# A two-layer graph network: every sixteenth iteration one gather of 128 rows moves from GpSimd to single-row loads of the sync engine

### Which function is being tuned?

```python
h_s = s @ lin1_ws * a * _inv(S_IN)                   # per node, 64 scalars
h_v = jnp.einsum('nci,cd->ndi', v, lin1_wv) * ...    # per node, 32 vectors
w = jax.nn.silu(edge_scalars @ fc_w1 ...) @ fc_w2    # per edge
es = h_s[edge_src]; ev = h_v[edge_src]               # the gather
mid = products of w, es, ev and edge_attr
agg = jax.ops.segment_sum(mid, edge_dst, num_segments=n)
o = agg @ lin2 ...
x = _layernorm(x + o)                                # then layer 1 in the same manner
```

### What was edited?

In each layer iterations 16, 32, ..., 96 have their last gather (`q = Q - 1`, `h = 1`) left out. The sync engine loads that tile's 128 indices into one partition (`far_idx`), and in the 15 iterations ahead reads them one by one into a register and issues a DMA of one row each into `far_rows`. In the sixteenth it copies the block into `rows[:, Q - 1, 1]`, and GpSimd waits for that copy ahead of its other gather of this group, which then raises the semaphore for both. The loops of the two engines are unrolled accordingly.

```diff
+FAR = 16
...
+    n_far = max(0, n_iter - 4) // FAR
...
+        far_rows = sb("far_rows", [P, D])
+        far_idx = sb("far_idx", [1, 2 * P], I32)
...
+            def far_list(k):
+                c = k % 2 * P
+                sp.dma_start(far_idx[:, c:c + P],
+                             ins["src"][FAR * (k + 1)][:, 2 * Q - 1:2 * Q].rearrange("p o -> o p"),
+                             allow_slow_non_contiguous=True).then_inc(far_listed, 16)
+
+            def far_fetch(i):
+                k, j = divmod(i - 1, FAR)
+                if k >= n_far:
+                    return
+                if j == FAR - 1:
+                    hold(sp, e.far[k], 16 * P)
+                    hold(sp, e.prod, i * Q)
+                    sp.dma_start(rows[:, Q - 1, 1], far_rows[:]).then_inc(e.far_copied, 16)
+                    return
+                if j == 0:
+                    hold(sp, far_listed, 16 * (l * n_far + k + 1))
+                    if k + 1 < n_far:
+                        far_list(k + 1)
+                for p in range(P * j // (FAR - 1), P * (j + 1) // (FAR - 1)):
+                    c = k % 2 * P + p
+                    node = sp.value_load(far_idx[0:1, c:c + 1], min_val=0, max_val=n_nodes - 1)
+                    sp.dma_start(far_rows[p:p + 1], h_dram[l][bass.ds(node, 1)]).then_inc(e.far[k], 16)
...
                 for i in range(1, n_iter - 1):
                     body(i, (i + 1) % 2)
                     if nodes_at(i, 6) is not None:
                         store1(nodes_at(i, 6))
+                    far_fetch(i)
             else:
-                body(1, 0)
-                with sp.Fori(2, n_iter - 2, 2) as i:
-                    body(i, 1)
-                    body(i + 1, 0)
+                for i in range(1, n_iter - 1):
+                    body(i, (i + 1) % 2)
+                    far_fetch(i)
...
-            def body(i, par):
+            def body(i, par, far=None):
                 hold(pool, e.index[par], 8 * i + 16 - 8 * par)
                 for q in groups(i):
                     hold(pool, e.prod, i * Q + q - Q + 1)
-                    for h in range(2):
+                    whole = far is None or q < Q - 1
+                    if not whole:
+                        hold(pool, e.far_copied, far)
+                    for h in range(2 if whole else 1):
                         pool.indirect_dma_start(
                             out=rows[:, q, h], out_offset=None, in_=h_dram[l][0:n_nodes],
                             in_offset=bass.IndirectOffsetOnAxis(ap=idx[:, par, 2 * q + h:2 * q + h + 1], axis=0),
-                        ).then_inc(e.rows[q], 16)
-
-            looped2(pool, n_iter, body)
+                        ).then_inc(e.rows[q], 16 if whole else 32)
+            body(0, 0)
+            if n_far:
+                with pool.Fori(0, n_far) as k:
+                    for j in range(FAR):
+                        body(k * FAR + (j + 1), (j + 1) % 2, far=k * 16 + 16 if j == FAR - 1 else None)
...
```

More of the change, by code:

```diff
@@ L291, in gnn_kernel @@
         cells_cleared = sem("cells_cleared")
+        far_listed = sem("far_listed")
         n1_tile = sem("n1_tile")
@@ L499, in __init__ @@
                 self.added = sem(f"e{n}_added")
+                self.far_copied = sem(f"e{n}_far_copied")
+                self.far = [sem(f"e{n}_far{k}") for k in range(n_far)]
                 self.window = sem(f"e{n}_window")
@@ L535, in edge_loads @@
                 features(0)
+                if n_far:
+                    far_list(0)
                 return
@@ L564, in body @@
                             in_offset=bass.IndirectOffsetOnAxis(ap=idx[:, par, 2 * q + h:2 * q + h + 1], axis=0),
-                        ).then_inc(e.rows[q], 16)
-            looped2(pool, n_iter, body)
+                        ).then_inc(e.rows[q], 16 if whole else 32)
+            body(0, 0)
+            if n_far:
+                with pool.Fori(0, n_far) as k:
+                    for j in range(FAR):
+                        body(k * FAR + (j + 1), (j + 1) % 2, far=k * 16 + 16 if j == FAR - 1 else None)
+            if n_iter - 3 > 1 + FAR * n_far:
+                with pool.Fori(1 + FAR * n_far, n_iter - 3, 2) as i:
+                    body(i, 1)
+                    body(i + 1, 0)
+            for i in range(1 + FAR * n_far + (n_iter - 3 - FAR * n_far) // 2 * 2, n_iter):
+                body(i, i % 2)
         def edge_silu(act, l, layer):
@@ L1263, in _ @@
                 sp.dma_start(step_rows(h_dram[0])[j], h0_slots[j % 2]).then_inc(n0_stored[j % 2], 16)
+            for p in range(2):
+                hold(sp, n0_stored[p], 16 * ((n_steps + 1 - p) // 2))
             edge_loads(sp, 0, 1)
@@ L1284, in _ @@
                 sp.dma_start(h_dram[1][t * P:t * P + rows_of(t)], own_cell(t).h).then_inc(late_stored, 16)
+            for p in range(2):
+                hold(sp, g_stored[p], 16 * ((early + 1 - p) // 2))
+            hold(sp, late_stored, 16 * n_late)
             edge_loads(sp, 1, 1)
```

### Where does the old version spend its time?

How to read it: one execution, slowest core, us unless ns; L and a number is a source line. 1 busy time by engine, 2 the same in 40 slices (tenths; PEclk the granted TensorE clock), 3 DMA queues, 4 the chain that set the end, 5 groups by cost and what they waited for, 6 DMA issues and landing times.

```text
span 2120.0 us, 43018 instructions
## 1 busy us (share of the span) xinstructions
PE 1887.8 (89%) x11181; PEld 1151.1 (54%) x11181; DVE 1380.9 (65%) x4732; ACT 610.0 (29%) x1405; POOL 1537.7 (73%) x1646
## 2 busy tenths in 40 slices
PE   5998889899889988988979998999988999899987
PEld 4454555455445544544546565656555655565554
DVE  5677777777777777777745655565555556556555
ACT  5234233333333333333322222222222222222222
POOL 1777777777777777777637777777777777777775
PEclk9999999999999999999977898798998899989898
DMA  5333333333333333333322222222222222222223
GB/s 173 93 95 95 94 98 93 94 93 97 95 94 93 98 94 94 97 96 93 87 76 70 71 71 69 67 70 72 70 70 70 71 71 70 71 71 68 70 72 83
DMA packets 141855, 179.46 MB, mean 85 GB/s; under 512 B 60517, under 2 KB 99941, under 8 KB 141450
## 3 DMA queue, kind: packets, MB, share of 16 engines
q0 software_dynamic: 77376, 132.16, 25.7%
q1 hardware_dynamic: 63162, 41.80, 7.2%
q10 hardware_dynamic: 1168, 3.64, 0.5%
HBM read 169.39 MB, written 7.95 MB: 84 GB/s over the span
## 4 chain that ended last, share of the span: by engine, by line
issue 21%; DMA 20%; DVE 17%; PE 16%; POOL 16%; DVEq 2%; SPq 1%; POOLq 1%; ACT 0%
DMA rows<-h_rows,idx 19%; POOL rows L562 16%; DVE prod L1011 9%; DVE prod L1007 4%; PE ps L702 4%; PE ps L708 2%; PE ps L717 2%; PE ps L672 2%; PE ps L893 1%; PE ps L907 1%; PE ps L698 1%; PE ps L897 1%; DVEq L1020 1%; DMA edge_in<-in_edge 1%; PE ps L670 1%
## 5 line engine op out<-in xcount | busy, mean ns | idle before, releaser
L562 POOL DMA_INDIRECT rows<-h_rows,idx x1612 | 1531.4, 950 | 566.6 <-issue 437.5
L576 ACT ACTIVATE hidden<-ps 128x128 f32<-128x128 f32 (+1 forms) x808 | 244.8, 329 | 1284.4 <-PE ps L673 504.6
L1007 DVE TENSOR_TENSOR prod<-ps,rows 128x256 f32<-128x256 f32 x806 | 338.1, 419 | 371.2 <-DMA rows<-h_rows,idx 139.5
L1011 DVE TENSOR_TENSOR prod<-ps,rows 128x288 f32<-128x288 f32 (+1 forms) x1612 | 572.7, 396 | 0.0
L717 PE MATMUL ps<-sel,part 128*128 128x96 f32 (+2 forms) x2828 | 403.2, 273 | 64.9 <-DVE acc L1024 56.2
L717 PEld LDWEIGHTS ps<-sel,part 128*128 128x128 f32 (+2 forms) x2828 | 350.9, 182 | 174.9 <-ACT part L583 90.9
L702 PE MATMUL ps<-weights,hidden 128*128 128x192 f32 x1612 | 418.3, 388 | 28.1 <-DVE prod L1011 25.5
L702 PEld LDWEIGHTS ps<-weights,hidden 128*128 128x128 f32 x1612 | 288.8, 213 | 169.1 <-ACT hidden L576 82.7
L708 PE MATMUL ps<-prod,whot 128*32 128x416 f32 (+1 forms) x3232 | 367.5, 530 | 0.2 <-issue 0.2
L1024 DVE TENSOR_TENSOR acc<-acc,ps 128x256 f32 (+1 forms) x404 | 155.4, 385 | 248.6 <-issue 209.7
L698 PE MATMUL ps<-weights,hidden 64*128 64x224 f32 x1612 | 269.8, 411 | 16.6 <-DVE prod L1011 12.7
(11 more groups left out here) (162 smaller groups left out, 1029.8 us busy)
## 6 DMA issues: line engine op xcount, KB each, us to landing
edge_in<-in_edge SPq DMA_DIRECT2D x101, 256.0 KB
rows<-h_rows,idx POOLq DMA_INDIRECT x1612
edge_in<-in_edge SPq DMA_DIRECT2D x202, 20.0 KB
h_rows<-h_out SPq DMA_DIRECT2D x46, 80.0 KB, 1.6
idx<-in_src SPq DMA_DIRECT2D x202, 4.0 KB
h_rows<-h_out SPq DMA_DIRECT2D x5, 400.0 KB, 4.5
attr<-in_attr ACTq DMA_DIRECT2D x1, 1616.0 KB, 11.8
out<-acc SPq DMA_DIRECT2D x4, 400.0 KB, 3.8
```

Source lines behind the costliest of these rows:

```text
L562: pool.indirect_dma_start(out=rows[:, q, h], out_offset=None, in_=h_dram[l][0:n_nodes], in_offset=bass.IndirectOffsetOnAxis(ap=idx[:, par, ...
L576: act.activation(hidden[:, q * wide:(q + 1) * wide], hid_ps[:, q * wide:(q + 1) * wide], ACT.Silu, scale=scale).then_inc(e.hidden, 1)
L1007: dve.tensor_tensor(prod[:, q, :, 0:2 * S].rearrange("p h (k c) -> p h k c", k=2), w[:, :, 0:2 * S].rearrange("p h (k c) -> p h k c", k=2) ...
L1011: ins_ = dve.tensor_tensor(prod[:, q, h, 2 * S:layer.pn].rearrange("p (k i c) -> p k i c", k=layer.k, i=3), spread(w[:, h, 2 * S:layer.wn] ...
```

### What were the times without the change?

| | |
|---|---|
| time, median of 3 | 2119.65 us |
| profiled execution: its own time / span | 2121.86 us / 2120.0 us |
| TensorE busy | 1887.8 us (89%) |
| VectorE busy | 1380.9 us (65%) |
| GpSimd busy | 1537.7 us (73%) |
| ScalarE busy | 610.0 us (29%) |
| chain that ended last, by line | row DMAs 19%, gather issue on GpSimd 16%, products 13% |
| granted TensorE clock, mean | 0.92 |

### What happened to the run time?

New time over old: 1.3385, so slower.

The kernel with the change took 2835.56 us (median of 4 runs, 2828.07 to 2844.70) beside 2118.22 us before (median of 4): 1.3385 times as long, 95% interval 1.3357 to 1.3414, or 717 us more. The profiled execution has a span of 2842.9 us. GpSimd and VectorE have no more work than before: GpSimd is busy 1519.8 us (1537.7 before), VectorE 1382.5 (1380.9). What was added lies on the sync engine, which the busy times do not count. TensorE is busy longer, 2130.8 us (1887.8), at a mean granted clock of 0.785 (0.920).

The account below looks back on a forecast made before the run. The prediction took GpSimd's gathers to pace the kernel, with added sync-engine row fetches overrunning the slack: 2119.65 - 15 + 92 = about 2197 us. It predicted 2195 us, 8 times in 10 between 2103 and 2340 us.

Parts of the forecast that it names:

- Its mechanism: Row fetches on the sync engine stand between index load and next feature load, delaying TensorE's mix in a two-iteration loop.
- the time per row: On the sync engine, one row's value load and DMA issue with computed address: put at about 0.9 us.
- the slack of each layer: Room before delayed features hold up GpSimd: 6 us in the second layer, more in the first, without a figure.
- the gain: On GpSimd, twelve gathers left out, at 1.25 us each: 15 us at most.
- 20 and 72: Predicted loss in us: perhaps 20 in the first layer, 72 in the second (0.8 us over 90 iterations).
- 7.6 us for the rows: Sync engine's time per iteration for 8.5 single-row fetches at about 0.9 us, ahead of the next feature load.
- the prediction's own rule: Fetch time beyond the 6 us slack lengthens each iteration by half, as the loop spans two; counted over 90 iterations.
- The 6 us of that iteration: Second layer: from products' end, about 1.1 us after radial matmuls at 1507.36, to GpSimd asking for the buffer at 1514.80.
- hardly a wait for the copy: The row block is copied where the iteration seemed to have time enough, so GpSimd should hardly wait there.
- The strongest way to the other side: Rows under 0.7 us each on the sync engine keep features inside 6 us of slack: about 2105 us; faster had 0.28.

### Why was the prediction wrong?

The prediction put the time at 2195 us and the range up to 2340 us; it was 2835.56 us. Its mechanism was right: the rows fetched one by one on the sync engine stand between the index load and the feature load, and lie in a loop of two iterations through TensorE, VectorE and GpSimd. What failed are terms of its sum, all to the same side: the time per row, the slack of each layer, and the gain. By the mean distance of index loads, over some 97 iterations, the loss was about 395 us in the first layer and 329 us in the second, where the sum had 20 and 72.

**The main cause.** In 90 iterations of each layer the sync engine spends 10.6 us (8.5 rows at 1.24 us) ahead of the features that TensorE's next mix needs. With the same number of single-row DMAs, 1536, but constant addresses and no value loads, at 0.29 us a row, the kernel took 2163.56 us in place of 2835.56, so it is the engine's time per row and not the traffic. With all loads and DMAs kept but moved behind the features it took 2541.39 us: 294 us of the loss come from their place in the loop. What is then left, a period of about 12.2 us, is the sync engine's own total time, 10.6 us for the rows and some 1.6 us for its other loads. This is a second limit that the prediction did not name: at its 7.6 us for the rows the engine would have needed 9.2 us, less than the 10.05 us of an iteration before.

**The time per row: predicted 0.9 us, measured 1.24 us.** The prediction took VectorE's idle time ahead of its own value load (0.52 us) and added a DMA issue. In the trace after, the read takes 0.49 us and the issue 0.26, so the two parts that it named were about right; missed was another 0.5 us per row: register operations and a check between the two (0.15, 0.02, 0.04 and 0.03 us), and 0.25 us of gaps between these pieces. 8.5 rows so take 10.6 us and not 7.6. By the prediction's own rule, half of what exceeds 6 us over 90 iterations, that alone turns the second layer's 72 us into 207.

**The slack: predicted 6 us and more in the first layer, measured 3.5 us in the second and 2.7 in the first.** With half of the rows fetched one by one (5.3 us) the mean distance of index loads grew from 10.05 to 11.39 us in the first layer and from 10.08 to 10.95 in the second, and with all (10.6 us) to 14.13 and 13.47, half a microsecond for each microsecond of fetches, and the lines lead back to those two slacks. The prediction read its 6 us from one iteration in which TensorE had waited only 1.14 us for its features. In the second layer after, TensorE had waited 5.58 us for its features when it began the mix at 2006.50, and the radial matmuls that free GpSimd's buffer ended at 2011.38, 4.9 us later, where it was 2.9 us before. It is no single case: over the 32 iterations of the second layer after in which the mix had waited over 4 us the mean was 4.86 us, and over all 101 iterations before it was 3.13 us. The granted clock of the two stretches says why (us, busy times of PE, PEld, DVE, ACT and POOL, then PEclk, DMA share, GB/s), first of the kernel after, then of the kernel before:

```profile
2006.00:2012.00 6.00, 5.50 (x20) 2.92 (x20) 0.58 (x2) 1.48 (x4) 0.00 (x0) 0.50 0.07 15
```

```profile
1504.00:1509.00 5.00, 4.58 (x24) 3.11 (x25) 2.68 (x11) 1.48 (x4) 3.78 (x5) 0.77 0.26 65
```

0.50 is the lower level, 1.2 GHz, granted after the wait; 0.77 before is a mixture of both levels. So the added wait lengthens the loop twice, by itself and by 1.7 to 2 us of slower matmuls behind it. A second, smaller part the prediction put at nothing: a gather that had waited for the products began 0.81 us after their end (median of the 80 gathers of the second layer that had waited over 2 us). The 6 us of that iteration so were 5.5 us (the gather at 1514.80, less 0.81, less the end of the products put at 1508.46), and 5.5 less 1.7 to 2 is 3.5 to 3.8, about the second layer's 3.5. Worked out from one iteration, this is an estimate. The Trainium skill, in "TensorE: Matmul & The Clock Gate" (HAM oscillation — how this bites in real kernels), describes matmuls that start at the lower clock again after each wait for a DMA. The 0.50 after a wait of 5.58 us agrees with it.

That the first layer would pay least (20 us) was wrong outright: it pays most, and this is the largest part of the miss. The prediction gave no figure for its slack, only that its mix had more of it; before, that mix had waited 19.6 us in all for its features, and the second layer's 36.0. Its period grew by 4.1 us, the second's by 3.4. Its features are larger and landed 2.6 to 3.2 us after their issue beside 1.6 to 2.2 us in the second layer, where the chain of the trace after passes through them (13 and 5 such passages). In an iteration around 836 us the matmuls of the node work took 4.8 us of the chain, but the second layer has node work in TensorE's stream too. Why the first layer's slack is the smaller one is so argued and not shown.

**The gain: predicted 15 us at most and hardly a wait for the copy, measured none.** With one block DMA in place of the single rows the kernel took 2118.84 us, 1.0013 times the time before (0.9997 to 1.0028). With nothing but the twelve gathers left out it took 2108.31 us, ratio 0.9960 (0.9946 to 0.9974). So 9 us of the 15 (5.5 to 11.4 by the interval) could be had, and the copy with what hangs on it takes them back: between the first and the last gather of the two layers GpSimd paused, beyond its pitch of 1.2525 us, 10.1 us in all before, 9.1 us with the gathers only left out, and 30.0 us with the copy, the last in an execution that was 9 us slower than the median of its kernel. With the copy moved behind the next features some 7 us of its price stayed (2115.82 us, ratio 0.9992; 3 to 11 us by the intervals), though TensorE's waits for features were back at 50.9 us, from 62.3, and 51.1 with the gathers only left out. So the features held up behind the copy are not the whole of its price. Why the timed gain of the gathers alone fell short of 15 us is open. It goes together with TensorE's clock, in which order no run shows: four of its twelve executions, with a granted clock of 0.930 or more, took 2103.46 to 2106.83 us and so had 11 to 14 us of it, and four with 0.923 or less took 2111.16 to 2116.62 us.

The sum by the measured terms: 3.39 us per iteration in the second layer and 4.07 in the first, over some 97 iterations each, are 724 us, beside 717 measured. This adds up what was measured; it does not explain the two slacks anew.

The strongest way to the other side, rows under 0.7 us each inside the slack, did not come about, and would have needed less than that: at 0.29 us a row the kernel was still slower by 2.35%, and with no single-row fetches at all, and one block DMA, it gained nothing.

### What carries over to other kernels?

An engine that shows little work may still stand ahead of everything in its order: before giving it more, see which of its later instructions somebody already waits for, and put the new work behind those. Count single-row fetches by the whole pitch of a value load and its DMA on that engine, not by the two instructions, and multiply. A slack read from one iteration holds only while TensorE's clock stays as it is: here the matmuls behind a wait of over 4 us took 4.86 us on average, where 3.13 us was the mean before. Work each layer's slack out from its own rows; the layer that was guessed here cost 395 us and not 20.

### What did the runs show of the hardware?

- A value load from SBUF and a DMA with the address that it gives follow each other on the sync engine at 1.24 us per pair; single-row DMAs of 640 bytes with constant addresses follow each other at 0.29 us (2.63 us for nine).
- GpSimd's indirect gather of 128 rows of 640 bytes kept its 0.95 us and its pitch of 1.25 us beside 1536 single-row DMAs of the sync engine: 950 ns on average before, 946 ns with them.
- TensorE's mean granted clock went from 0.92 to 0.785 with the waits, and its busy time for the same 11181 matmuls from 1887.8 to 2130.8 us.
- A gather of GpSimd that had waited for VectorE's products began 0.81 us after their end (median of 80 in the second layer after), where gathers that did not wait followed the one before after 0.30 us.
